# Mixing weights loaded during the image passes, centred one mode at a time; a pass's constants in one transfer; the root's constant as a 33rd column

## The diff under test

Eight weight loads of the next mixing pass are issued in quads 8 to 15 of the image pass before it, into a buffer that all passes share. The mixing pass centres one `ky` at a time on VectorE, with the signs folded into the last operation, and its loops are written out. The host packs a pass's constants into one array. The sum of squares takes 33 columns, the last of which holds the constant and is filled once.

```diff
+def load_weights(eng, T, layer, q):
+    piece = q.n - 8
+    if not 0 <= piece < 8:
+        return
+    side, rin, rout = piece // 4, piece // 2 % 2, piece % 2
+    names = (("w1r", "w1i"), ("w2r", "w2i"))[side]
+    at = 64 * side + 32 * rin
+    eng.dma_start(T["mix_raw"][at:at + 32, rout, :, :].rearrange("p c m -> p (c m)"),
+                  T[names[rin != rout]][layer].rearrange("i o x y -> i (o x y)")).then_inc(T["weights_in"], 16)
...
 # image passes: first_pass (was forward_pass with layer -1), middle_pass, final_pass
-                for dst, src in loads:
-                    sp.dma_start(dst, src).then_inc(consts_in, 16)
+                sp.dma_start(pack[:, :], T["pack_middle"][layer]).then_inc(consts_in, 16)
...
                 def body(q):
                     load_in(q)
                     load_y(q + 1)
+                    load_weights(sp, T, layer + 1, q)
...
-        square = m.sb("square", [128, 2, 512])
+        square = m.sb("square", [128, 2, 16, C + 1])
-                pool.memset(powers[:, 0, :], C * EPS).then_inc(filled, 1)
+                pool.memset(square[:, :, :, :], C * EPS).then_inc(filled, 1)
...
-                    pool.tensor_tensor(ssq[:, g % 4, :], ssq[:, g % 4, :], powers[:, 0, :], ALU.add).then_inc(eps_added, 1)
-                    pool.wait_ge(eps_added, n + 1)
-                    pool.tensor_tensor(rstd[:, g % 4, :], ssq[:, g % 4, :], powers[:, 1, :], ALU.pow).then_inc(rooted, 1)
+                    pool.tensor_tensor(rstd[:, g % 4, :], ssq[:, g % 4, :], power[:, :], ALU.pow).then_inc(rooted, 1)
...
-                        dve.tensor_reduce(ssq[:, g % 4, :], square[:, g % 2, :].rearrange("p (n c) -> p n c", c=C), AX.X,
+                        dve.tensor_reduce(ssq[:, g % 4, :], square[:, g % 2, :, :], AX.X,
                                           ALU.add).then_inc(summed, 1)
...
-                        act.activation(square[:, g % 2, :], accs[g % 4][:, :], ACT.Square).then_inc(squared, 1)
+                        act.activation(square[:, g % 2, :, 0:C], accs[g % 4][:, :].rearrange("p (n c) -> p n c", c=C), ACT.Square).then_inc(squared, 1)
...
 # mix_pass, VectorE
-                dve.wait_ge(consts_in, 16 * 9)
-                for side in range(2):
-                    p = 64 * side + 32
-                    mm = dve.tensor_scalar(flat[p:p + 32, 0, :], flat[p:p + 32, 0, :], -1.0, None, ALU.mult)
-                    mm.then_inc(negated, 1)
-                dve.wait_ge(negated, 2)
-                dve.tensor_reduce(mean[:, :, :], raw[:, :, :, :].rearrange("p r c m -> p r m c"), AX.X, ALU.add).then_inc(summed, 1)
-                dve.wait_ge(summed, 1)
-                for rout in range(2):
-                    dve.scalar_tensor_tensor(out=raw[:, rout, :, :], in0=mean[:, rout, :].unsqueeze(1).broadcast_to([128, C, M1 * M2]),
-                                             scalar=-1.0 / C, in1=raw[:, rout, :, :], op0=ALU.mult, op1=ALU.add).then_inc(centred, 1)
...
+                dve.wait_ge(T["weights_in"], 16 * 8 * (layer + 1))
+
+                def weights(ky):
+
+                    u = ky % 2
+                    by_c = raw[:, :, :, :].rearrange("p r c (x y) -> p r x c y", y=M2)[:, :, :, :, ky]
+                    wait(dve, mixed, ky - 1)
+                    wait(dve, w_cut, 2 * (ky - 1))
+                    dve.tensor_reduce(mean[:, u, :, :], by_c, AX.X, ALU.add).then_inc(averaged, 1)
+                    dve.wait_ge(averaged, 2 * ky + 1)
+                    dve.wait_ge(shared, 1)
+                    dve.tensor_tensor(mean[:, u, :, :], mean[:, u, :, :], share[:, :].unsqueeze(2).broadcast_to([128, 2, M1]), ALU.mult).then_inc(averaged, 1)
+                    dve.wait_ge(averaged, 2 * ky + 2)
+                    for r in range(2):
+                        dve.scalar_tensor_tensor(out=wk[:, u, :, r, :], in0=by_c[:, r, :, :], scalar=sign[:, r:r + 1],
+                                                 in1=mean[:, u, r, :].unsqueeze(2).broadcast_to([128, M1, C]),
+                                                 op0=ALU.mult, op1=ALU.add).then_inc(w_cut, 1)
...
+                weights(0)
+                for ky in range(M2):
+                    copy_turned(ky)
+                    if ky + 1 < M2:
+                        weights(ky + 1)
```

More of the change, by code:

```diff
@@ L84, in shape_constants, with width, places, packed @@
             "k_pick": f(pick, 128)}
+FIRST_PACK = (("ident", 128), ("f1", 32), ("gm", 64), ("gain", 1), ("shift", 1), ("fc0w", C), ("mask", 32))
+MIDDLE_PACK = (("ident", 128), ("gi", 128), ("emat", 128), ("centre", 128), ("block", 128), ("convrow", C), ("biascol", 1),
+               ("gain", C), ("shift", C), ("f1", 32), ("gm", 64))
+LAST_PACK = (("ident", 128), ("gi", 128), ("emat", 128), ("centre", 128), ("block", 128), ("convrow", C), ("biascol", 1),
+             ("gain", 1), ("shift", 1), ("w1", 128), ("b1", 1), ("w2", 64), ("b2", 1), ("w3", 32), ("b3", 1))
+def width(pack):
+    return sum(n for _, n in pack)
+def places(tile, pack):
+    found, at = {}, 0
+    for name, n in pack:
+        found[name] = tile[:, at:at + n]
+        at += n
+    return found
+def packed(pack, **given):
+    out = np.zeros((128, width(pack)), np.float32)
+    for name, at in places(out, pack).items():
+        rows = np.asarray(given[name], np.float32)
+        at[0:rows.shape[0], :] = rows
+    return out
+def packs(v):
+    column = lambda a: np.tile(np.asarray(a).reshape(-1, 1), (128 // np.asarray(a).size, 1))
+    row = lambda a: np.tile(np.asarray(a).reshape(1, -1), (128, 1))
+    shared = dict(ident=v["k_ident"], gi=v["k_gi"], emat=v["k_e2"], centre=v["k_centre"], block=v["k_block"], f1=v["k_f2"], gm=v["k_g2"])
+    fc0w = np.concatenate([np.tile(np.asarray(v["fc0_w"]), (32, 1)), np.asarray(v["fc0_b"]).reshape(1, C)], 0)
+    first = packed(FIRST_PACK, gain=column(v["ln0_g"]), shift=column(v["ln0_b"]), fc0w=fc0w, mask=v["k_fc0"], **shared)
+    conv = lambda n: dict(convrow=np.tile(np.asarray(v["conv_w"])[n], (QI, 1)), biascol=column(np.asarray(v["conv_b"])[n]))
+    ln_g, ln_b = np.asarray(v["ln_g"]), np.asarray(v["ln_b"])
+    middle = np.stack([packed(MIDDLE_PACK, gain=row(ln_g[n]), shift=row(ln_b[n]), **conv(n), **shared) for n in range(LAYERS - 1)])
+    w3 = np.zeros((128, 32), np.float32)
+    for i in range(2):
+        w3[64 * i:64 * i + 64, i] = np.asarray(v["fc3_w"]).reshape(-1)
+    n = LAYERS - 1
+    last = packed(LAST_PACK, gain=column(ln_g[n]), shift=column(ln_b[n]), w1=np.tile(np.asarray(v["fc1_w"]), (QI, 1)),
+                  b1=column(v["fc1_b"]), w2=v["fc2_w"], b2=column(v["fc2_b"]), w3=w3, b3=column(v["fc3_b"]), **conv(n), **shared)
+    return {"pack_first": first, "pack_middle": middle, "pack_last": last}
 class Quad:
@@ L149, in column_of, with first_pass @@
     return 6 * e + 3 * pair + k
-def forward_pass(nc, layer, T):
-    first = layer < 0
-    ZU = 2 if first else 7
+def first_pass(nc, T):
+    ZU = 2
     with ExitStack() as ctx:
[L157 to L161, removed]
+        m = Store(nc, ctx, "p0")
+        pack = m.sb("pack", [128, width(FIRST_PACK)])
+        part = places(pack, FIRST_PACK)
+        ident, gain, shift, f1, gm = (part[k] for k in ("ident", "gain", "shift", "f1", "gm"))
+        fc0w, mask = part["fc0w"][0:97, :], part["mask"][0:97, :]
+        power = m.sb("power", [128, 16])
         ssq = m.sb("ssq", [128, 4, 16])
         rstd = m.sb("rstd", [128, 4, 16])
-        square = m.sb("square", [128, 2, 512])
+        square = m.sb("square", [128, 2, 16, C + 1])
         normed = m.sb("normed", [128, 2, 512])
[L166 to L188, removed]
+        xs = m.sb("xs", [128, 2, 128, 3])
+        xb = m.sb("xb", [128, TILES, QI, 3])
+        xt = m.sb("xt", [97, 2, 4, 128])
+        fc0 = m.sb("fc0", [97, 32, C])
+        fc0sum = m.sb("fc0sum", [97, 1])
+        fc0mean = m.sb("fc0mean", [97, 1])
+        fc0c = m.sb("fc0c", [97, C])
         hout = m.sb("hout", [128, 2, PX])
@@ L213, in forward_pass @@
         x_stored = [m.sem(f"x_stored{k}") for k in range(2)]
[L215 to L232, removed]
+        hdst = T["h"][1]
+        ALL_IN = 16
+        FILLS, NPREP = 3, 5
         unit = lambda q, g: q.n * GROUPS + g
@@ L278, in load_in @@
                         return
[L279 to L289, removed]
-                def body(q):
[L292 to L296, removed]
+                    wait(sp, z_made, (q.n - 2) * ZU + 1)
+                    sp.dma_start(xs[:, q.parity, :, :].rearrange("p a b -> p (a b)"), T["x"][q.n]).then_inc(in_loaded[q.parity], 16)
+                def body(q):
+                    load_in(q + 1)
+                    load_weights(sp, T, 0, q)
                 quad_times(sp, body, last=QUADS)
@@ L405, in z_copy @@
                     wait(act, z_made, q.n * ZU + k + 1)
-                    if first and k == 0:
+                    if k == 0:
                         wait(act, z_made, q.n * ZU)
@@ L472, in prepare @@
```

(117 more changed lines are left out.)

234 lines of the change are left out of this document (70 added, 164 removed).

## What the kernel has to compute

```python
h = layer_norm(x @ fc0_w + fc0_b, ln0_g, ln0_b)
for i in range(4):                                   # WIDTH 32, modes 12 x 12
    w1, w2 = w1r[i] + 1j * w1i[i], w2r[i] + 1j * w2i[i]     # 32 x 32 x 12 x 12 each
    x_ft = rfft2(h)
    out_ft[:, :, :12, :12] = einsum('bixy,ioxy->boxy', x_ft[:, :, :12, :12], w1)
    out_ft[:, :, -12:, :12] = einsum('bixy,ioxy->boxy', x_ft[:, :, -12:, :12], w2)
    h = irfft2(out_ft) + einsum('bchw,oc->bohw', h, conv_w[i]) + conv_b[i]
    h = layer_norm(h, ln_g[i], ln_b[i])              # over the 32 channels
    if i < 3: h = gelu(h)
h = gelu(gelu(h @ fc1_w + fc1_b) @ fc2_w + fc2_b) @ fc3_w + fc3_b
```

## Baseline

| what | value |
| --- | --- |
| time, median of 3 (lowest to highest) | 12885.89 us (12885.31 to 12896.03) |
| the profiled execution: time, span | 12909.49 us, 12907.7 us |
| busy over the span: PE, DVE, ACT, POOL | 11854.1, 9426.7, 8490.8, 4916.4 us |
| power of a root, 128x16: middle passes (x768), first pass (x256) | 3030 ns, 2911 ns |
| load of one mode's spectrum, 768 KB (x48), issue to landing | 11.3 us |
| store of one mode's result, 768 KB (x48), issue to landing | 9.5 us |
| first to last cut of weights on GpSimd, four mixing passes | 919.9 to 4510.7 us |

### Its profile

How to read it: one execution, slowest core, us unless ns; L and a number is a source line. 1 busy time by engine, 2 the same in 40 slices (tenths; PEclk the granted TensorE clock), 3 DMA queues, 4 the chain that set the end, 5 groups by cost and what they waited for, 6 DMA issues and landing times. The chain is left out here.

```text
span 12907.7 us, 208428 instructions
## 1 busy us (share of the span) xinstructions
PE 11854.1 (92%) x63008; PEld 7450.5 (58%) x63008; DVE 9426.7 (73%) x22601; ACT 8490.8 (66%) x17701; POOL 4916.4 (38%) x4689
## 2 busy tenths in 40 slices
PE   8978996998799789999699779999999999999999
PEld 4546665665566544444388655555555555555555
DVE  6755774776577545555688748888888888888887
ACT  5645663665366346666499647777777777777776
POOL 8966883887488444444200001111111111111110
PEclk9988997999799889999899889999999999999999
DMA  2245446444644621111000130000000000000000
GB/s 91 99 118 149 155 164 134 162 154 154 143 158 156 150 61 47 47 47 53 8 1 1 50 113 7 14 8 14 8 14 7 14 7 14 8 7 14 7 8 12
DMA packets 876591, 831.18 MB, mean 64 GB/s; under 512 B 624900, under 2 KB 821572, under 8 KB 838084
## 3 DMA queue, kind: packets, MB, share of 16 engines
q1 hardware_dynamic: 479236, 472.44, 12.3%
q10 hardware_dynamic: 396288, 346.06, 8.8%
HBM read 448.99 MB, written 369.43 MB: 63 GB/s over the span
## 5 line engine op out<-in xcount | busy, mean ns | idle before, releaser
L2360 PE MATMUL ff_kvp<-ff_w,ff_table 128*128 128x512 f32 x8192 | 4220.0, 597 | 0.2 <-ACT ff_kvt L2247 0.2
L2281 ACT ACTIVATE ff_e<-ff_sump,ff_minus 128x512 f32<-128x512 f32 x4096 | 2813.1, 687 | 1270.0 <-PE ff_sump L2352 1256.1
L2197 DVE SCALAR_TENSOR_TENSOR ff_w<-ff_sump,ff_e 128x512 f32<-128x512 f32 x4096 | 2790.1, 685 | 653.9 <-ACT ff_e L2281 611.1
L2352 PE MATMUL ff_sump<-ff_zt,ff_pick 128*128 128x512 f32 x4096 | 3214.6, 785 | 2.4 <-DVE ff_w L2197 1.5
L730 POOL TENSOR_TENSOR p_rstd<-p_ssq,p_powers 128x16 f32<-128x16 f32 x768 | 2326.8, 3030 | 60.1
L2360 PEld LDWEIGHTS ff_kvp<-ff_w,ff_table 128*128 128x128 f32 x8192 | 1436.1, 190 | 716.4 <-issue 594.7
L2352 PEld LDWEIGHTS ff_sump<-ff_zt,ff_pick 128*128 128x128 f32 x4096 | 776.6, 190 | 1064.5 <-issue 745.7
L2115 POOL TENSOR_TENSOR ff_nthr<-ff_minus,ff_thr 128x1 f32<-128x1 f32 x512 | 96.9, 189 | 2425.1 <-DVE ff_thr L2188 2425.1
L902 PEld LDWEIGHTS p_acc<-p_wconv,p_hin 128*128 128x128 f32 x6144 | 758.0, 194 | 430.2 <-issue 427.7
L2122 POOL TENSOR_TENSOR ff_cand<-ff_best 128x64 f32<-128x64 f32 (+1 forms) x1024 | 253.1, 268 | 1732.1 <-DVE ff_best L2157 1732.1
L902 PE MATMUL p_acc<-p_wconv,p_hin 128*128 128x128 f32 x6144 | 885.0, 288 | 0.0
(11 more groups left out here) (269 smaller groups left out, 23448.0 us busy)
## 6 DMA issues: line engine op xcount, KB each, us to landing
h_odd<-p_hout ACTq DMA_DIRECT2D x64, 2048.0 KB, 6.7
p_hin<-h_odd SPq DMA_DIRECT2D x64, 2048.0 KB, 12.8
h_even<-p_hout ACTq DMA_DIRECT2D x64, 2048.0 KB, 8.0
p_hin<-h_even SPq DMA_DIRECT2D x64, 2048.0 KB, 10.3
spectrum_in<-p_xq ACTq DMA_DIRECT2D x256, 144.0 KB, 2.4
m_xi<-spectrum_in SPq DMA_DIRECT2D x48, 768.0 KB, 11.3
spectrum_out<-m_yo ACTq DMA_DIRECT2D x48, 768.0 KB, 9.5
p_yq<-spectrum_out SPq DMA_DIRECT2D x128, 288.0 KB, 12.6
```

Source lines behind the costliest of these rows:

```text
L2197: dve.scalar_tensor_tensor(out=w[:, c % 4, :], in0=sump[c % 3][:, :], scalar=0.0, in1=e[:, c % 4, :], op0=ALU.is_ge, op1=ALU.mult).then_in ...
L2281: act.activation(e[:, c % 4, :], sump[c % 3][:, :], ACT.Exp, bias=minus8[:, 0:1]).then_inc(exped, 1)
L2352: pe.matmul(sump[c % 3][:, :], pick[:, place % 2, c % 8, :], zt[:, b.parity, place, :], start=True, stop=True).then_inc(summed, 1)
L2360: pe.matmul(kvp[:, :], table[:, b.u, c, :], w[:, c % 4, :], start=(c == 0), stop=(c == KCH - 1)).then_inc(kv_made, 1)
```

## Expected

Weight work ahead of the first matmul was taken to bound mixing passes, GpSimd's root the first image pass, and TensorE, partly waiting on roots, the middle ones. 150 + 130 + 50 = 330 us off gave 12560 us, range 12480 to 12680.

## Measured

The edit saved 1.6% of the run time.

The changed kernel takes 12686.3 us (median of 4, 12684.65 to 12687.89); the kernel before took 12890.96 us beside it (median of 4). The ratio is 0.9841, with a 95% interval of [0.9824, 0.9858]: 205 us or 1.6% faster, where 330 us were forecast, and just above the top of the range (12680 us).

A forecast was written before the change was run, and what follows sets the result against it.

The forecast's parts named there:

- the mixing passes: Four mixing passes: with weights already in SBUF the first mixing matmul comes sooner; 38 us off each, 150 us.
- the root: GpSimd's root in image passes: without the added constant, 50 us off the first and some 80 off three middle ones.
- the weight loads: Weight loads, now one to a quad in image passes, find transfer engines at half load and cost nothing visible.
- The constants: Constant loads starting image passes: packing saves 7 us three times, 15 in the first, 14 in the last; 50 us.
- The strongest way to the other side: Image passes: 33-element rows, strided writes slow squares and sums by 0.6 us a unit, 460 us, 13020 us; slower 0.03.

## Looking back

### Why the prediction was right and wrong

The forecast was 330 us off, 12560 us with a range of 12480 to 12680; measured were 205 us off, 12686.3 us. The main cause of the measured 205 us is the mixing passes, 616.7 us together before and 429.4 after. With the weight loads put back at their start they took 517.6 us, so 88 us come of loading the weights early and 99 of centring a mode at a time. The forecast missed its range because two other steps failed: the root was counted at 130 us and gave 45, and the weight loads were put at nothing and gave back 75. Had either step held, the time would have been inside the range. That it lies only 6 us outside is luck: the mixing passes gave 37 us more than was counted.

**The mixing passes, forecast 150 us: measured 187.** The mechanism held: weights no longer stand ahead of the first mixing matmul, which in the first of the passes comes 12.7 us after its first issue instead of 61. The term was sized too small by 37 us. It took 61 - 20 us a pass, and 14 us in all back for two spectrum loads that used to hide in that time. The first mode's own way is 12.6 to 13.8 us, not 20, because the centring hides behind the landing, and the first spectrum of a pass lands in 5.7 to 6.7 us and not in the 11.3 of the median of all: 27 us. And from the first mixing matmul to the end the four passes took 376.7 us against 372.3 before, so 4 us were given back and not 14.

**"The weight loads cost nothing I can see": wrong, 75 us.** The step looked at the mean share of the transfer engines (half) and not at what else is under way at that moment of the quad: from 1224 to 1240 us the share is 0.95 to 1.05, and 12 us later it is 0.00. The load is put 1.7 us behind the image load, and 10 us later ScalarE issues the spectrum stores; it is held 3.3 to 4.7 us there instead of 0.8, and TensorE and VectorE, which live on its copies, wait behind; behind its wait TensorE then runs some 6 us at a granted clock of 0.50 (1.2 GHz). Quads (four images each) with a load took 31.3 to 34.2 us instead of 29.84, 68 us together. With the same loads issued some 20 us later in the quad the kernel took 12619.8 us, 75 us less than the changed kernel by the two ratios (0.9783 and 0.9841), at a higher transfer rate; with the stores issued by SyncE instead and the loads left in place it took 12590.8 us (one run, of whose gain 76 us lie in the middle passes). Both had quads of 29.84 us with a load, but for one of 30.09. That is shown; why ScalarE's queue is held and SyncE's isn't stays open. The Trainium skill ("DMA: Bandwidth & Descriptors", section "Issuing engines are not separate DMA queues") says that all transfers run on the same 16 engines and that another issuing engine saves only the sequencer's time for the issue, usually small. The runs agree in the kind of saving, and differ in its size: here it was 3 to 4 us in a quad with a weight load, on the engine that could least spare it.

**The root, forecast 130 us (50 in the first pass, 80 in the middle ones): measured 45.** The forecast took the root for what paces the first pass and for what TensorE waits on in the middle ones (its 80 us go with the 1017 us that a middle pass takes, not with the 1150 it names). With the root's constant in a 33rd column alone, in the kernel before, 12850.4 us against 12895.6; 16 us of it lie in the quads of the first pass and 22 in those of the middle ones. In the first pass GpSimd was indeed the pace, busy 341 of 350 us, but the next limit stood at 24.9 us a quad, half a microsecond below 25.4, and not where TensorE's busy time (0.944 of 24.9, 23.5 us) suggests: with the power replaced by a 0.2 us addition (which leaves out the normalising) the quads still took 24.91 us. What sets them is open; TensorE's largest wait there is for a copy of ScalarE's, 15.3 us of 400. In the middle passes the step read TensorE's wait "for the normalised bank" as a wait for the root, since the root feeds that operation. It isn't: with the same 0.2 us addition in place of the power the quads took 29.83 us instead of 29.84, and that wait was 14.7 us in 290 against 14.8. What is left as the cause, and was only read from the waits, is the order of the programs: VectorE waits 32.6 us of those 290 for TensorE's transforms, whose copies stand ahead in its program. VectorE's own waits for the root went from 90.0 us to 2.5 in the three middle passes, and the quads got only 0.23 us each of that. The 7 of the 45 us that lie outside the quads are within the interval (30 to 66 us).

A piece of that term was also taken back by GpSimd itself: in the middle passes its power takes 3157 ns on average now and took 3030 before, while in the first pass it takes 2900. The middle passes have two VectorE operations a unit (scale and shift) that read two operands in SBUF. In the run with the short root 762 of the 768 additions of the middle passes start during one of these two and took 588 to 596 ns; the other six took 213 to 215 ns, as all in the first pass do (213 to 217). In the kernel before, the small addition's time follows what is left of such an operation: some 216 ns with 100 to 150 ns left, 378 with 300, 595 with 500. The Trainium skill ("SBUF — State Buffer", section "SBUF: two separate sides") says that VectorE with two SBUF inputs and a GpSimd operation that reads SBUF lock each other out of a shared port pair for a whole instruction. The traces agree. The addition that the change removes used to absorb part of that wait (343 ns on average in the middle passes, 217 in the first), and the power now meets it. By the run with the short root this costs nothing here.

**The constants, forecast 50 us: borne out by the traces, about 53.** The first transposes of the input start at 5.3 us instead of 20.3; the first image load comes 7.6 us sooner after the pass's first issue in each of three middle passes, and 15.5 us sooner in the last, which took 12.7 us less as a whole. No run had this part alone.

**The strongest way to the other side** (rows of 33 making squares and sums slower) didn't happen: the sum took 691 instead of 676 ns and the square 598 as before.

Together: 187 + 45 + 53 - 75 = 210 us, against 205 measured. The agreement is closer than its terms: 187 and 53 are of one execution on either side, and 45 and 75 are known to some 20 us or worse (the loads cost 68 by the quads). In the middle passes they come to 68 - 22 - 23 = 23 us more, where the traces have 7: one pass started 7 us faster, at a granted clock of 0.84 in its first 84 us against 0.68 to 0.74 in the other passes of both kernels, and their ends took 11 us less together. No run has looked at these.

### What to carry to other kernels

A transfer that is "free" by the mean load of the engines still has to be placed in the period: look at the load in slices of the period, at which engine issues the next one behind it, and whether that engine has work that others wait for; if so, move the load to the quiet half of the period, or the issue to an idle sequencer. A row "A waits for B's tile" names the last operation, not what made it late, and a high busy share tells neither that shortening the operation will help nor how near the next limit stands; making the suspected operation nearly free in one run does. When a stage is limited by work that stands ahead of its first step, doing that work piece by piece gave as much here (99 us) as moving its loads out of the stage (88 us).

### What the runs showed of the hardware

Two stores of 144 KB each, issued from ScalarE, mostly take 0.8 us to issue, and 3.3 to 4.7 us when SyncE has issued a weight load of 576 KB (32 partitions of 18 KB) 10 us before, with an image load of 2 MB and a spectrum load of 288 KB ahead of it; the same two stores issued from SyncE behind that load take 0.8 us. SyncE in turn took 23.1 us to issue two spectrum loads behind eight such weight loads. The weight load itself lands 14 to 17 us after its issue there, and 5 us after it in the quiet part of the quad. GpSimd's addition of 128x16 takes 214 ns alone and 592 ns when it starts early in a VectorE operation with two operands in SBUF, and its power of the same size 2900 and up to 3329 ns. And after a wait of 1.97 us TensorE's granted clock was 0.50 (1.2 GHz) from 1240 to 1246 us, 0.90 in the next 4 us and 1.00 before.
